# Causal mask of a self attention: set by GpSimd in the exponentials instead of added by TensorE to the scores

**Trace summary.** One profiled execution on the slowest core, in us unless ns is written; L12 is line 12 of the kernel. 1 busy time (PEld: TensorE's weight loads), 2 busy tenths in 40 slices (PEclk: granted clock), 3 DMA queues, 4 the chain that ended last, 5 costly groups with the idle time before them and its releaser, 6 DMA issues. The chain is left out here.

```text
span 1311.8 us, 26518 instructions
## 1 busy us (share of the span) xinstructions
PE 1090.9 (83%) x8602; PEld 756.0 (58%) x8602; DVE 697.0 (53%) x3341; ACT 605.2 (46%) x1521; POOL 479.1 (37%) x728
## 2 busy tenths in 40 slices
PE   6999787899949999989896869885779999962883
PEld 4777555677625666664344656885543444542773
DVE  7666374233368677545464651113748888765012
ACT  3554456333268677434122432332553666631552
POOL 4767426143317544540004454442020000067343
PEclk9999799899969999999995975997775999985897
DMA  8789701231179960011730033663050222105533
GB/s 230 237 231 170 191 21 50 82 102 40 52 98 123 163 104 2 1 55 41 148 71 1 2 104 103 176 171 101 2 164 25 58 58 68 31 17 167 139 98 101
DMA packets 154054, 124.60 MB, mean 95 GB/s; under 512 B 14041, under 2 KB 132201, under 8 KB 153928
## 3 DMA queue, kind: packets, MB, share of 16 engines
q1 hardware_dynamic: 139704, 106.77, 36.5%
q0 software_dynamic: 7168, 12.83, 3.0%
q10 hardware_dynamic: 7056, 3.42, 1.0%
HBM read 88.12 MB, written 37.70 MB: 96 GB/s over the span
## 5 line engine op out<-in xcount | busy, mean ns | idle before, releaser
L955 ACT ACTIVATE L_Z<-L_Z,L_nmx 128x154 f32<-128x154 f32 x256 | 105.2, 413 | 43.6 <-DVE L_nmx L1002 43.3
L3476 DVE CUSTOM_DVE_ANT_0 L3s_masked<-L3s_psS,L3s_trilw 128x512 f32<-128x512 f32 (+3 forms) x256 | 109.8, 487 | 26.8 <-PE L3s_psS L3303 26.2
L325 POOL TENSOR_TENSOR L_Z<-L_Z,L_mx 128x512 f32<-128x512 f32 x84 | 87.5, 1041 | 67.8 <-DVE L_mx L700 67.8
L3431 ACT ACTIVATE L3s_E<-L3s_psT 128x512 f32<-128x512 f32 (+1 forms) x192 | 87.8, 530 | 51.0 <-PE L3s_psT L3316 50.8
L846 POOL TENSOR_TENSOR L_Z<-L_Z,L_rin 128x488 f32<-128x488 f32 x64 | 64.0, 999 | 103.3 <-DVE L_rin L1010 103.3
L871 PE MATMUL L_psS<-L1k_G,L_xnT 128*128 128x462 f32 x192 | 84.7, 541 | 2.2 <-DVE L_nmx L1002 0.9
L700 DVE CUSTOM_DVE_ANT_0 L_Z<-L_psS,L_Z 128x154 f32<-128x154 f32 x256 | 63.4, 313 | 31.3 <-PE L_psS L381 29.7
L1002 DVE CUSTOM_DVE_ANT_0 L_Z<-L_psS,L_mask 128x154 f32<-128x154 f32 x256 | 67.9, 314 | 12.9 <-PE L_psS L871 12.2
L556 ACT ACTIVATE L_E<-L_psT 128x512 f32<-128x512 f32 x84 | 46.4, 596 | 54.5 <-PE L_psT L394 54.4
L1020 DVE COPY L_PT<-L_psT 122x512 f32<-122x512 f32 x64 | 43.7, 682 | 40.2 <-PE L_psT L881 39.3
L3314 PE MATMUL L3s_psT<-L3s_QS,L3s_KS 75*128 75x512 bf16 (+3 forms) x256 | 61.7, 318 | 0.0
(11 more groups left out here) (626 smaller groups left out, 2817.4 us busy)
## 6 DMA issues: line engine op xcount, KB each, us to landing
L_Z<-in_fside_Bx16xSxS SPq DMA_DIRECT2D x16, 1232.0 KB, 7.0
L2f_w<-in_L_ffn_W SPq DMA_DIRECT2D x39, 256.0 KB, 2.8
slotsL<-empty SPq DMA_DIRECT2D x1, 8320.5 KB, 76.0
L1m_cb<-comb_rows SPq DMA_DIRECT2D x8, 1024.0 KB, 9.9
L3f_w<-in_L_ffn_fc_w SPq DMA_DIRECT2D x32, 256.0 KB, 4.3
L0f_w<-in_L_ffn_W SPq DMA_DIRECT2D x24, 256.0 KB, 4.2
L3s_QS<-q_parts SPq DMA_DIRECT2D x144, 32.0 KB
L3s_KS<-k_parts SPq DMA_DIRECT2D x48, 96.0 KB
```

The costliest lines, as they stand in the source:

```text
L325: nc.gpsimd.tensor_tensor(Z[:, t % NZ, h, 0:KM_], Z[:, t % NZ, h, 0:KM_], top.broadcast_to([P, HG, KM_]), ALU.subtract).then_inc(z_ready, 1)
L955: last = nc.scalar.activation(Z[:, t % 2, h], Z[:, t % 2, h], ACT.Exp, scale=-1.0, bias=nmx[:, t % 2, h:h + 1], accum_out=sums[:, t % 2, h ...
L3431: nc.scalar.activation(E[:, g.par, h, EO[group[0]]:EO[group[0]] + wd], psT[:, k, 0:wd], ACT.Exp).then_inc(t_free, 1)
L3476: last = nc.vector.tensor_tensor_reduce(masked[:, k, at:at + wd], psS[:, k, at:at + wd], trilw[:, S - wd:S], 1.0, LOW, ALU.add, ALU.max, m ...
```

**Old kernel.**

- median of 3 runs: 1308.88 us (1308.04 to 1309.35)
- the profiled execution: time, span: 1313.73 us, 1311.8 us
- PE, DVE, ACT, POOL busy, share of the span: 83%, 53%, 46%, 37%
- mask matmuls (L3316) in all, busy by the profile: 256, 49.1 us
- first and last mask matmul: 999.2 us, 1160.0 us
- exponentials (L3431) in all: 192, 87.8 us
- chain that ended last: GpSimd's sends (L1723): 1% of the span

**Reference program.**

```python
x = layer_norm(hidden_states, ln1_w, ln1_b)
q = (x @ q_w + q_b) / math.sqrt(HEAD)
...
scores = jnp.einsum('bhqd,bhkd->bhqk', q, k)
causal = jnp.tril(jnp.ones((s, s), bool))
scores = jnp.where(causal, scores, neg)
attn = jax.nn.softmax(scores, axis=-1)
ctx = jnp.einsum('bhqk,bhkd->bhqd', attn, v)
...
hidden = resid + (ctx @ o_w + o_b)
xt = layer_norm(hidden, ln2_w, ln2_b).reshape(T, D)
logits = xt @ router_w
```

**Patch.** The mask matmuls and their constant go. After each exponential, GpSimd sets the part of the diagonal blocks above the diagonal in `E` to zero with an affine select (three per head: one block, two blocks, one block), and values wait for the twelfth of these instead of the twelfth exponential. GpSimd's roots and second copies are given places between the selects of heads.

```diff
-                nc.vector.tensor_copy(sa.triub[:], m.const["triu"])
...
+            def cut(g, h):
+                for k, group in enumerate(TG):
+                    pool.wait_ge(t_free, g.n(12, 3 * h + k + 4))
+                    if len(group) == 2:
+                        at = E[:, g.par, h, S:EW].rearrange("p (a x) -> p a x", a=2)[:, :, 0:P]
+                        pattern = [[0, 2], [1, P]]
+                    else:
+                        at = E[:, g.par, h, EO[group[0]]:EO[group[0]] + P]
+                        pattern = [[1, P]]
+                    nc.gpsimd.affine_select(out=at, in_=at, pattern=pattern, compare_op=ALU.is_ge, fill=0.0, base=0,
+                                            channel_multiplier=-1).then_inc(causal, 1)
+
+            def route_batches(r, h):
+                if (r, h) == (14, 1):
+                    route.root(pool, own, 0)
+                if (r, h) == (14, 2):
+                    route.root(pool, own, 1)
+                if (r, h) == (15, 0):
+                    route.second_copies(pool, 0)
+                    route.root(pool, own, 2)
+                if (r, h) == (15, 2):
+                    route.second_copies(pool, 1)
...
                 nc.gpsimd.tensor_copy(VG[:, g.par], V[:, g.b * TB:(g.b + 1) * TB, at:at + VW4]).then_inc(vg_ready, 1)
-                if r == NGR - 2:
-                    route.root(pool, own, 0)
-                    route.root(pool, own, 1)
-                    route.second_copies(pool, 0)
-            route.root(pool, own, 2)
-            route.second_copies(pool, 1)
+                for h in range(HG):
+                    cut(g, h)
+                    route_batches(r, h)
...
-                        pe.matmul(psT[:, k, at:at + wd], KS[0:TR + 3, g.slot, h, t * P:(t + 1) * P], QS[0:TR + 3, g.slot, h, t * P:S],
-                                  start=(n == 0), stop=False, skip_group_check=True)
-                        last = pe.matmul(psT[:, k, at:at + P], identb[:], triub[:], start=False,
-                                         stop=(n == len(tiles) - 1), skip_group_check=True)
+                        last = pe.matmul(psT[:, k, at:at + wd], KS[0:TR + 3, g.slot, h, t * P:(t + 1) * P], QS[0:TR + 3, g.slot, h, t * P:S],
+                                         start=(n == 0), stop=(n == len(tiles) - 1), skip_group_check=True)
...
                 if j == 0:
-                    pe.wait_ge(t_free, g.n(12, 15))
+                    pe.wait_ge(causal, g.n(12, 12))
```

More of the change, by code:

```diff
@@ L2813, in open @@
         self.mv, self.std, self.r = sb("mv", [P, NT, 2]), sb("std", [P, 2, NT]), sb("r", [P, 2, NT])
-        self.identb, self.triub = sb("identb", [P, P], BF), sb("triub", [P, P], BF)
+        self.identb = sb("identb", [P, P], BF)
         self.trilw, self.onesb = sb("trilw", [P, S]), sb("onesb", [3, HG, S], BF)
@@ L3172, in self_attention @@
     QS, KS, max_parts, stack_in = sa.QS, sa.KS, sa.max_parts, sa.stack_in
-    trilw, identb, triub = sa.trilw, sa.identb, sa.triub
+    trilw, identb = sa.trilw, sa.identb
     with ExitStack() as ctx:
@@ L3198, in self_attention @@
         rin_done, divided = sem("rin_done"), sem("divided")
-        newton_step, biased = sem("newton_step"), sem("biased")
+        newton_step, biased, causal = sem("newton_step"), sem("biased"), sem("causal")
         ot_full, ot_done, p_full, p_free = sem("ot_full"), sem("ot_done"), sem("p_full"), sem("p_free")
```

**Outcome.** The kernel now needs 1.4% more time.

The changed kernel takes 1324.49 us (median of 10 runs, 1320.19 to 1334.35) where the kernel before took 1308.17 us in the same comparison (10 runs): 1.0141 times as long, 95% interval 1.0107 to 1.0176.

What follows compares the result with a forecast made beforehand. The prediction took VectorE's maxima together with TensorE to set the pace of the steady steps. With 6 us gained there and 11 us lost in the last two steps it forecast 1314 us, range 1304 to 1321.

Steps and rivals of the forecast that it cites:

- The delay of the last two steps: GpSimd's queue, groups 14 and 15: selects behind Newton roots start values 8 us, then about 3 us more, later; 11 us lost.
- What a mask matmul is worth: TensorE's queue, steady steps: each matmul occupies 0.06 us, four per head 0.23 us; two of four heads gain, 0.45 us a step.
- What a select costs and where it hides: GpSimd: 0.3 to 0.6 us per select, ending 0.5 to 0.8 us behind exponentials; VectorE's long run hides about 0.7 us.
- Over 12 to 14 steps 6 us gained: Steady steps of self attention: removing mask matmuls gains 0.45 us a step, 6 us over 12 to 14 steps.

**Why the direction was right and the size was wrong.**

The main cause of the measured loss (16.3 us, 1.0141 times before) is GpSimd's queue in the last two steps. The new selects of the mask stand there behind the routing's Newton roots, TensorE's values of the last two groups wait for them 8.5 and 3.1 us, and the sends to the experts start later by 12.1 us. With selects in the last two groups alone the kernel took 1319.2 us where before took 1304.4 (1.0098); with the twelve selects of a group kept together and the roots put behind them it took 1308.2 us against 1306.1 (1.0024). The second cause, which the prediction did not have, is that TensorE's clock falls in the steady steps (groups 0 to 12, 9.57 us each at full clock). That costs about as much, about 13 us, and turns the gain there into a loss.

- **The delay of the last two steps: right.** The forecast was that the selects behind the roots delay the values of group 14 by 8 us, and those of group 15 and the sends by 11 us. Counted from ScalarE's copy of group 12's values, the trace shows 7.2, 11.8 and 12.1 us. What it left out is small: these values also ran at 1.2 GHz (1.93 us for eight matmuls instead of 1.06), after TensorE had stood still for 8.5 us.
- **What a mask matmul is worth: right.** Forecast 0.45 us a step; with mask matmuls and selects both taken out of groups 0 to 13 a step fell from 9.81 to 9.33 us, 0.48 us. A mask matmul occupied 0.06 us of TensorE's queue. The Trainium skill (TensorE: Matmul & The Clock Gate, "Wait — 56ns, not 53.3ns?") has 55 to 56 ns between matmuls of 128 columns at full clock. The trace agrees with its 0.06 us.
- **What a select costs and where it hides: right in the size, incomplete in the place.** Forecast 0.3 to 0.6 us; measured 0.30 us for one block and 0.41 us for two. A step's last select ends 0.46 us after the last exponential, where 0.5 to 0.8 us was expected, and at full clock the step shows no cost of that wait beyond what follows. The selects slow down VectorE's cut of the maxima (it splits the row maxima into bf16 parts), three small instructions from 523 to 769 ns, and this lies in the run that sets the pace: the step is 9.57 us with selects and 9.33 us without, where the three take 175 or 176 ns each again. Half of the gain goes there. The Trainium skill (SBUF — State Buffer, "Who interferes with whom") says that a VectorE instruction with two inputs in SBUF contends with a GpSimd instruction that reads SBUF. The two subtractions are of that kind and agree with it, 174 and 175 ns to 257 and 300; the cast, with one input, also went from 174 to 212, and why is not shown here.
- **"Over 12 to 14 steps 6 us gained": the step that failed.** It carried 0.45 us a step through the whole stage, and put at nothing what the selects do to VectorE and what the change does to TensorE's clock. At full clock a step gains 0.24 us, some 3 us in all, and the clock does not stay full. With selects in groups 0 to 13 alone the kernel was about 8 us slower than before (1.0062). In its trace the clock fell in three steady steps (11.1 to 12.6 us each, granted clock down to 0.64 over 5 us) and once more in the step after them. With 14 matmuls that nobody reads put into TensorE's wait, the same kernel took 1301.1 us, 5 us less than before (0.9962, interval 0.9937 to 0.9987), at full clock in all steady steps. So the falls cost about 13 us. In the steady steps they need both parts of the change: with the mask matmuls kept beside the selects there were none (1309.2 us), and with neither matmuls nor selects none either (1298.3 us, with one fall after them). The Trainium skill (TensorE: Matmul & The Clock Gate, "What's actually happening") says that the throttled clock is the default and activity releases it. The runs agree, as work without use kept the clock at 1.00.

The sum in the forecast's terms: about 13 us lost at the end where 11 were forecast, and about 8 us lost instead of 6 gained by the other fourteen groups: 5 us gained at full clock, as with the unread matmuls, and about 13 lost to the falls. So the direction was right for the reason given, the queue behind the roots. The parts add up to 1.60%, the whole to 1.41% (1.07 to 1.76).

The spread of the changed kernel's times goes with the clock. Its executions below 1326 us have a mean granted clock of 0.877 to 0.882 over the whole program, those above 1332 us 0.870 to 0.876, and the kernel before has 0.886 or more in the runs with a clock on record. What stays open is why the clock falls in some steps and not in others with the same wait of 1.0 us.

**What to carry to other kernels.**

Before work is moved to an engine with time to spare, look at what else stands in its queue at the moment when the other engine needs the result; a short instruction behind a long one costs the long one, and putting the awaited ones first took about 10 of 13 us back here (a loss of 0.98% became 0.24%). Work removed from TensorE is not only time: where an added wait comes with it, look at the granted clock of each stretch, and price a step that falls to 1.2 GHz. And price an instruction on GpSimd also by what it does to VectorE's instructions beside it.

**What was not expected of the hardware.**

- TensorE's clock fell to 1.2 GHz in some steady steps whose longest wait was 1.0 us, at the selects, after four matmuls of 128 columns a head had been taken out. Either alone left it at 2.4 GHz in the steady steps. A step of 9.57 us then took 11.0 to 12.6 us.
- Work without use made a kernel faster: with 14 matmuls of 128 columns a step, in a wait, it took 1301.1 us (0.9962 times before), without them 1312.2 us (1.0062 times).
- An affine select over two blocks (128x256) took 413 ns, over one (128x128) 298 ns.
